# VectorE's pairwise products walked slot by slot instead of row by row in a DLRM/CIN tower

### What does this kernel compute?

```python
e = jnp.stack([tbl_f[ids[:, f]] for f in range(26)], axis=1)          # 512 x 26 x 32
x1 = einsum('bik,bjk,hij->bhk', e, e, W1) + b1                        # H = 128
x2 = einsum('bik,bjk,hij->bhk', x1, e, W2) + b2
z  = concatenate([x1, x2], axis=1).sum(-1)                            # 512 x 256
h  = relu(concatenate([z, dense_ctx], axis=1) @ W_top1 + b_top1)      # 512
h  = relu(h @ W_top2 + b_top2)                                        # 256
y  = h @ W_top3
```

### What was edited?

The three places that multiply fields now call one helper. It walks the same elements in another order: the slot is the outer axis and the pair row the inner one. So an instruction writes runs of n adjacent fp32 in `pairs`, reads the n fields of a slot with a stride of 32 elements (128 bytes), and takes the other factor as one element repeated n times. Before, the row was outside and the slot inside: both inputs were read contiguously, 32 elements at a time, and the output was written with a stride of one slot of `pairs`.

```diff
-            def rows_of(at, n):
-                return pairs[:, :, at:at + n].rearrange("p s r -> p r s")
+            def product(at, i, n, j):
+
+                return nc.vector.tensor_tensor(
+                    pairs[:, :, at:at + n], emb_t[:, i:i + n, :].rearrange("p f s -> p s f"),
+                    emb_t[:, j:j + 1, :].rearrange("p f s -> p s f").broadcast_to([P, SLOTS, n]), ALU.mult)
 
             def multiply_pairs(js):
                 for j in js:
                     at, i = pairs_with(j)
                     n_i = min(j, FIELDS - 1) + 1 - i
-                    last = nc.vector.tensor_tensor(
-                        rows_of(at, n_i), emb_t[:, i:i + n_i, :],
-                        emb_t[:, j:j + 1, :].broadcast_to([P, n_i, SLOTS]), ALU.mult)
+                    last = product(at, i, n_i, j)
                 return last
...
                 for j in range(BASE):
                     row = at + pairs_with(j)[0]
-                    nc.vector.tensor_tensor(rows_of(row, j + 1), emb_t[:, 0:j + 1, :],
-                                            emb_t[:, j:j + 1, :].broadcast_to([P, j + 1, SLOTS]), ALU.mult)
+                    product(row, 0, j + 1, j)
...
                 for j in range(SPLIT, MID_STOP):
                     row, n_i = at + pairs_with(j)[0], j + 1 - SPLIT
-                    nc.vector.tensor_tensor(rows_of(row, n_i), emb_t[:, SPLIT:j + 1, :],
-                                            emb_t[:, j:j + 1, :].broadcast_to([P, n_i, SLOTS]), ALU.mult)
+                    product(row, SPLIT, n_i, j)
```

### Where does the old version spend its time?

How to read it: one execution, slowest core, us unless ns; L and a number is a source line. 1 busy time by engine, 2 the same in 40 slices (tenths; PEclk the granted TensorE clock), 3 DMA queues, 4 the chain that set the end, 5 groups by cost and what they waited for, 6 DMA issues and landing times.

```text
span 189.8 us, 3483 instructions
## 1 busy us (share of the span) xinstructions
PE 155.6 (82%) x1274; PEld 150.2 (79%) x1274; DVE 106.4 (56%) x357; ACT 96.3 (51%) x218; POOL 117.3 (62%) x111
## 2 busy tenths in 40 slices
PE   6899995449989990059999990999999369999995
PEld 6799983349989990059999990999999269999983
DVE  1782899599980593589007946940594698000010
ACT  2189979817959010015988010398911019984011
POOL 5877778797887787787777877877787600000000
PEclk9999997558999999556999997599999979999999
DMA  5940000000000000000000000000000000000000
GB/s 151 380 172 21 14 14 7 14 7 16 7 10 16 13 7 14 13 14 11 14 17 14 7 14 15 11 11 13 14 10 10 14 0 0 0 0 2 0 3 0
DMA packets 5342, 5.08 MB, mean 27 GB/s; under 512 B 2353, under 2 KB 4529, under 8 KB 5330
## 3 DMA queue, kind: packets, MB, share of 16 engines
q0 software_dynamic: 3360, 1.72, 5.2%
q1 hardware_dynamic: 1906, 3.15, 4.7%
q10 hardware_dynamic: 64, 0.07, 0.2%
HBM read 4.93 MB, written 0.00 MB: 26 GB/s over the span
## 4 chain that ended last, share of the span: by engine, by line
POOL 60%; PE 18%; issue 17%; DMA 3%; POOLq 1%; DVE 1%; ACT 1%; DVEq 0%
POOL emb L277 60%; PE tri_ps L606 7%; PE z_ps L618 5%; PE h_ps L666 2%; DMA idx<-in_ids 1%; DMA emb<-in_tbl,idx 1%; PE h_ps L648 1%; PE tri_ps L648 1%; POOLq L107 1%; PE y_ps L676 1%; PE tri_ps L666 0%; PE h_ps L628 0%; DVE diag L239 0%; PE h_ps L623 0%; ACT h_sb L794 0%
## 5 line engine op out<-in xcount | busy, mean ns | idle before, releaser
L277 POOL DMA_INDIRECT emb<-in_tbl,idx x104 | 115.8, 1114 | 32.4 <-issue 31.4
L606 PE MATMUL tri_ps<-diag,pairs 128*112 128x108 f32 (+1 forms) x512 | 57.7, 280 | 21.0 <-DVE diag L239 21.0
L606 PEld LDWEIGHTS tri_ps<-diag,pairs 128*112 128x112 f32 (+1 forms) x512 | 56.9, 196 | 21.5 <-issue 21.5
L757 ACT COPY triples<-tri_ps 112x352 f32<-112x352 f32 (+1 forms) x64 | 50.2, 855 | 38.3 <-PE tri_ps L606 37.8
L338 DVE TENSOR_TENSOR pairs<-emb_t 128x384 f32<-128x384 f32 (+13 forms) x108 | 49.6, 617 | 0.1
L618 PE MATMUL z_ps<-triples,fold 106*128 106x128 f32 (+1 forms) x352 | 40.3, 276 | 0.0
L618 PEld LDWEIGHTS z_ps<-triples,fold 106*128 106x128 f32 (+1 forms) x352 | 39.6, 192 | 0.7 <-ACT triples L757 0.7
L364 DVE STREAM_TRANSPOSE emb_t<-emb 128x448 f32<-128x448 f32 (+2 forms) x12 | 5.6, 466 | 43.5 <-DMA emb<-in_tbl,idx 43.5
L239 DVE COPY diag<-emb_t 32x288 f32<-32x288 f32 (+2 forms) x42 | 17.0, 406 | 0.7
L773 ACT ACTIVATE z_sb<-z_ps,b2x 128x128 f32<-128x128 f32 x4 | 1.5, 368 | 27.7 <-PE z_ps L618 27.7
L505 DVE TENSOR_SCALAR h_sb<-tri_ps,vec_sb 128x128 f32<-128x128 f32 x2 | 0.6, 348 | 23.8 <-PE tri_ps L648 23.8
(11 more groups left out here) (95 smaller groups left out, 128.4 us busy)
## 6 DMA issues: line engine op xcount, KB each, us to landing
emb<-in_tbl,idx POOLq DMA_INDIRECT x104, 2.4
wt_sb<-in_W_top SPq DMA_DIRECT2D x2, 512.0 KB
w_sb<-in_L_rec_W SPq DMA_DIRECT2D x1, 768.0 KB, 5.9
w_sb<-in_L_rec_W SPq DMA_DIRECT2D x1, 576.0 KB, 7.0
w_sb<-in_L_rec_W SPq DMA_DIRECT2D x1, 338.0 KB, 4.5
w_sb<-in_L_rec_W SPq DMA_DIRECT2D x1, 320.0 KB, 7.4
idx<-in_ids SPq DMA_DIRECT2D x1, 52.0 KB, 2.4
dense_sb<-in_dense_ctx ACTq DMA_DIRECT2D x1, 32.0 KB, 2.2
```

Of the source, the lines that this page charges most:

```text
L277: nc.gpsimd.indirect_dma_start(out=emb[:, t % 2, col:col + EMB], out_offset=None, in_=tables[f], in_offset=bass.IndirectOffsetOnAxis(ap=id ...
L606: last = nc.tensor.matmul(tri_ps[0:ROWS[t], run % BANKS, q * width:(q + 1) * width], pairs[:, s, START[t]:START[t + 1]], diag[:, s, :, :]. ...
L757: nc.scalar.copy(dst[:, r * PER_BANK:(r + 1) * PER_BANK, :, :], tri_ps[0:ROWS[t], run % BANKS, 0:PER_BANK * GROUPS * THIRD].rearrange("p ( ...
```

### How fast was the old version?

| | |
|---|---|
| median of 3 runs | 191.76 us (191.19 to 195.9) |
| profiled execution, its own time | 191.59 us |
| its span in the trace | 189.8 us |
| GpSimd busy | 117.3 us (62%), of it the gathers 115.8 us |
| TensorE busy | 155.6 us (82%) |
| VectorE busy | 106.4 us (56%), of it the products of the line L338 49.6 us in 108 instructions |
| ScalarE busy | 96.3 us (51%) |
| TensorE's idle time ahead of the triples (L606) | 21.0 us, ended by the copies into `diag` |
| chain that ended last | GpSimd 60%, TensorE 18%, issue 17%, DMA 3% |

### What happened to the run time?

New time over old: 1.102, so slower.

The change makes the kernel slower: the median goes from 193.27 us to 212.29 us, a ratio of 1.102 (95% interval 1.096 to 1.109). Some executions run in a slower state, which medians include and ratios leave out. The profiled execution of after took 210.21 us, with a span (from the first to the last instruction) of 208.4 us; that of before had a span of 189.8 us.

The account below looks back on a forecast made before the run. GpSimd's gathers were taken to bound the kernel. Products a third shorter would free 10.5 x 1/3 = 3.5 us, less some luck of phase: 191.8 - 3 = about 189 us, 8 in 10 between 183 and 203.

Parts of the forecast that it names:

- What bounds the kernel: GpSimd's gathers: 18 us of the path are gathers held up, about 10.5 us of that by VectorE's products.
- The length of the products doesn't matter in itself: VectorE's products are off the path; in the last tile they end some 0.8 us before TensorE can want them.
- The products get a third shorter: VectorE's products, priced mainly by a strided copy (414 ns against 735 ns for 288 elements): 14 us a tile becomes about 9.5.
- Held time goes in proportion to the products' length: GpSimd's gathers beside products: of 10.5 us held, a third, 3.5 us, leaves the path.
- The way to slower: Contiguous two-input writes hold GpSimd two thirds of VectorE's time: 22 us against 10.5, about 203 us; slower by over 2%: 0.30.

Follow-up runs that it names:

- all contiguous: The kernel before, with pairs stored row by row so products read and write contiguously and TensorE reads its weights with a stride; 208.85 us against 193.99 us.

### Why was the prediction wrong?

**The cause of the outcome.** The kernel became slower (193.27 to 212.29 us, a ratio of 1.102) because VectorE now reads its first input with a stride, and while it does so GpSimd's gathers, which set the pace of the kernel, are held up for longer. The 104 gathers went from 115.8 to 134.3 us busy, and the span grew by the same amount (18.5 and 18.6 us). With the strided read alone taken out of the changed kernel (the same elements read in the order of memory, so the products are of wrong pairs) the gathers were back at 113.4 us and the time at 189.11 us, against 192.94 us for the kernel before. With a strided read alone put into the kernel before (again with wrong pairs) the gathers took 133.7 us and one execution 209.62 us. So the cause is shown from both sides.

In the table, "products while gathering" is the time in which VectorE ran products ahead of the start of the last gather, and "held beside products" is the part of it that lies inside a gather, ahead of its last 0.944 us, which is the length of an undisturbed one.

| kernel | walk | write | read of the varied input | products while gathering | held beside products | share |
|---|---|---|---|---|---|---|
| before | rows | strided | contiguous | 48.5 us | 10.3 us | 21% |
| all contiguous | rows | contiguous | contiguous | 34.3 us | 7.7 us | 22% |
| changed, reads made contiguous | slots | contiguous | contiguous | 34.4 us | 7.9 us | 23% |
| before, read strided | rows | strided | strided, by n elements | 51.4 us | 27.9 us | 54% |
| changed | slots | contiguous | strided | 49.1 us | 28.0 us | 57% |
| changed, write strided | slots | strided | strided | 49.0 us | 24.0 us | 49% |
| changed, inputs swapped | slots | contiguous | strided, as second input | 50.0 us | 36.7 us | 73% |
| changed, each product a copy of its first input | slots | contiguous | strided, no other | 30.0 us | 17.9 us | 60% |

Three kernels whose reads are contiguous lie at 21 to 23%, five whose reads are strided at 49 to 73%. The last one has no contiguous counterpart, so for copies the effect of the stride is not shown.

**What bounds the kernel: right.** The prediction said that the gathers set the pace, that some of their time is time held up beside VectorE's instructions, and that about 10.5 us of it belong to the products. The trace gives 10.3 us. In the six kernels that leave TensorE's reads as they were, the span less the gathers' busy time is 73.8 to 74.7 us, while the gathers' time itself goes from 113.4 to 142.6 us.

**The length of the products doesn't matter in itself: right.** The prediction put the products' own length off the path, also in the last tile. From the start of the last gather to the end of the span it took 40.2 us before (149.60 to 189.8) and 40.6 us after (167.79 to 208.4), so the tail is worth 0.4 us of the 18.6.

**The products get a third shorter: wrong, and the first step that failed.** The prediction priced the new product by a copy with the same stride, which took 414 ns for 288 elements, and expected the repeated second input to be free. The product of 288 elements took 655 ns, and the run of 14 stayed at 6.67 us (6.71 before). With each product replaced by a copy of its first input, the instruction of 288 elements takes 399 ns with the strided read, so the low price belongs to one input. With two inputs it takes 655 ns when one is strided and 447 ns when neither is. The better row was there and was set aside: in the trace of before, an addition of 168 elements with one strided source took 471 ns, which is 2.8 ns an element against 1.4 ns for the copy.

**Held time goes in proportion to the products' length: wrong, and this step set the sign.** The forecast kept the share of the products' time that is held, about a quarter, and scaled it with their length. The share depends on how they read: 21 to 23% with contiguous reads, 57% in the changed kernel. So 28.0 us of 49.1 us were held, in place of the 7 us that 10.5 x 2/3 had left.

**The way to slower was named, with the wrong cause and too small.** The prediction's rival said that contiguous writes hold GpSimd off for two thirds of VectorE's time, as beside the additions into `fold_t`, and came to 203 us. The 13 additions beside which it had seen a gather of 3.45 us do write contiguous runs, but each also reads its second source with a stride, as the new products do. With contiguous writes and contiguous reads the share is 22 to 23%. The rival's 22 us of held gathers were 6 us short of the 28.0 us, because it multiplied the high share by products that had become a third shorter. These two steps hang together: the strided read that holds GpSimd off also keeps a product of two inputs long. So the true case lay outside the range.

**A block, and not a slower pace.** The gather of 5.53 us in the changed kernel ran beside a run of products and ended 0.77 us after the last of them, most of the 0.94 us of a whole gather. SBUF — State Buffer in the Trainium skill, section "SBUF: two separate sides", says that VectorE and GpSimd share a pair of ports under an exclusive lock, which a VectorE instruction with two SBUF inputs takes for its whole length against a GpSimd operation that reads SBUF; the other engine blocks. The trace agrees that a gather, whose indices lie in SBUF, is blocked. By that rule the order of reading would make no difference, but the share was 23% with contiguous reads and 57% with strided ones.

Reading with a stride costs VectorE time as well: 655 ns for a product of 288 elements against 447 ns. The same page of the Trainium skill, in "Door 1: The DMA port swizzle", says that SBUF is read in 16-byte lines and that each access that crosses to a new line pays a penalty. The runs agree for these products.

**What stays open.** Why a strided read raises the share is not settled: the runs show that it does for products of two inputs, in both walks. The hold sits beside the wide products: of the time of those with 256 elements or more, 84% was held in the changed kernel, 36% in the same kernel with contiguous reads and 32% in the kernel before; beside those of up to 96 elements none was held in these three. Contiguous reads can block a gather too, only more rarely: in the changed kernel with contiguous reads three gathers of 3.12 to 3.14 us ended about 0.8 us after a run of products. Nor is it settled what sets the share within 49 to 73%; a strided write seems to lower it and a strided second input to raise it, but each rests on one run.

### What carries over to other kernels?

Where GpSimd issues the gathers that bound the kernel, look at how VectorE reads while they run: a stride on a VectorE input cost 17.7 us here in held gathers, though VectorE's run of 14 products was no longer than before (6.67 against 6.71 us). Price an instruction from a row with the same number of inputs and the same stride on them: the copy's 414 ns was far from the product's 655 ns. And when an operand is to be rearranged, ask who reads it next. With the products stored row by row, VectorE's largest group of products took 34.1 us in place of 49.6 us, but TensorE then read its weights with a stride and the kernel took 208.85 us against 193.99 us.

### What did the runs show of the hardware that was not expected?

- **Reading with a stride of 128 bytes costs next to nothing for runs of up to three elements.** In the changed kernel a product of 96 elements (n = 3) took 255 ns, with contiguous reads 251 ns; at 128 elements (n = 4) it was 370 against 286 ns, and at 288 elements 655 against 447.
- **Without any stride, two-input fp32 products run at about 1.0 ns an element**: from 128 to 288 elements the time goes from 286 to 447 ns, 161 ns for 160 elements. With a strided read (after) it is about 1.8 ns: 655 - 370 = 285 ns for 160 elements. With a strided write (before) it is about 2.0 ns: 730 - 418 = 312 ns. Having both strides is hardly worse than having one: the run of 14 products took 6.75 and 6.97 us with both (one run each), 6.71 and 6.67 us with one, and 4.55 and 4.58 us with none.
- **One-input copies hold the gathers as much as two-input products do** if they cover all 128 partitions and read with a stride (60%, one run). The copies into `diag`, which read with the same stride in 32 partitions each, hold them for under 2 us in every run. These two differ in more than the partitions, so why is not shown.
- **TensorE's weight loads with a stride of 128 bytes** took longer: a load of the weights for the triples went from 196 to 280 ns on average, their matmul from 280 to 351 ns, and the group of 512 matmuls from 57.7 to 96.8 us busy. The granted clock was not lower for it: 0.97 of full speed over the span against 0.90 before.
